# Order of quantization, weight rounding and late parameters in the gates stage of a four-layer kernel

**Profile.** The page is one execution under the profiler, slowest core; times in us unless marked ns, Lnnn a source line. Parts: engine busy times, 40 slices in busy tenths (PEclk is TensorE's granted clock), DMA queues, the critical chain, the costliest instruction groups (busy, mean ns, idle before and its releaser), DMA issues. The chain is left out here.

```text
span 927.0 us, 16881 instructions; the slowest of 8 cores (918.3 to 927.0 us)
## 1 busy us (share of the span) xinstructions
PE 683.0 (74%) x5282; PEld 349.5 (38%) x5297; DVE 660.0 (71%) x1373; ACT 541.0 (58%) x687; POOL 257.6 (28%) x246
## 2 busy tenths in 40 slices
PE   1233573145769999999975796899999998565886
PEld 0112332122536433333333384643333334334474
DVE  3676757886685899999617557589999971887632
ACT  5867863126833388777871633337777787254422
POOL 1121336345744004000002643310350000354443
PEclk9997778557979799999996997989999999778897
DMA  8994000021035101000003103410100000021000
GB/s 263 333 316 172 0 1 1 0 89 60 1 99 114 36 2 36 2 2 2 1 2 78 70 2 109 107 43 2 36 2 2 2 2 2 30 118 42 0 1 12
DMA packets 18469, 50.78 MB, mean 55 GB/s; under 512 B 3904, under 2 KB 10957, under 8 KB 15950
## 3 DMA queue, kind: packets, MB, share of 16 engines
q1 hardware_dynamic: 18376, 49.70, 17.2%
q10 hardware_dynamic: 8, 0.00, 0.0%
HBM read 45.16 MB, written 4.47 MB: 54 GB/s over the span
## 5 line engine op out<-in xcount | busy, mean ns | idle before, releaser
L2865 ACT ACTIVATE arena<-ps 128x1024 f32<-128x1024 f32 x256 | 247.6, 1022 | 76.4 <-PE ps L2719 75.9
L2813 DVE TENSOR_REDUCE arena<-ps 128x1 f32<-128x512 f32 x448 | 276.2, 684 | 13.9 <-PE ps L2689 11.9
L2735 PE MATMUL ps<-arena 128*32 128x256 f32 x2048 | 158.6, 390 | 3.4 <-ACT arena L2865 1.5
L2689 PE MATMUL ps<-arena 48*128 48x512 bf16 x480 | 155.2, 392 | 1.9 <-DVE arena L2810 1.6
L2719 PE MATMUL ps<-arena 49*128 49x512 bf16 x512 | 114.7, 381 | 4.8 <-ACT arena L2865 4.1
L2689 PEld LDWEIGHTS ps<-arena 48*128 48x128 bf16 x480 | 41.6, 94 | 121.2 <-issue 117.0
L2018 POOL TENSOR_TENSOR arena<-arena,neghalf 128x4 f32<-128x4 f32 (+1 forms) x12 | 16.9, 1406 | 239.7 <-DVE arena L1984 130.7
L162 ACT ACT_TABLE_LOAD x15 | 19.2, 1283 | 98.0 <-PEq L2205 21.4
L2152 PE MATMUL ps<-arena,w 128*128 128x512 bf16 (+1 forms) x236 | 60.3, 418 | 17.0 <-DVE arena L2144 14.1
L2735 PEld LDWEIGHTS ps<-arena 128*32 128x32 f32 x2048 | 43.4, 108 | 69.6 <-issue 64.2
L2651 POOL COPY arena<-arena 128x64 f32<-128x64 f32 x64 | 11.6, 236 | 168.2 <-PE ps L2735 167.9
(11 more groups left out here) (389 smaller groups left out, 1226.9 us busy)
## 6 DMA issues: line engine op xcount, KB each, us to landing
arena<-in_ada_w SPq DMA_DIRECT2D x6, 1536.0 KB, 23.1
arena<-in_w SPq DMA_DIRECT2D x7, 1024.0 KB, 11.4
arena<-qk SPq DMA_DIRECT2D x72, 64.0 KB, 2.3
qk<-arena SPq DMA_DIRECT2D x16, 256.0 KB, 2.4
arena<-in_cond_w SPq DMA_DIRECT2D x1, 3584.0 KB, 12.7
arena<-in_w SPq DMA_DIRECT2D x3, 768.0 KB, 8.1
arena<-in_w SPq DMA_DIRECT2D x1, 2048.0 KB, 24.8
arena<-in_ada_w SPq DMA_DIRECT2D x1, 1792.0 KB, 9.7
```

Source lines behind the costliest of these rows:

```text
L2689: return nc.tensor.matmul(m.ps[:, bank:bank + BANK], q_st[rows, s, j // 2, q * P:(q + 1) * P], k_st[rows, s, j // 2, half * BANK:(half + 1 ...
L2735: mm = nc.tensor.matmul(m.ps[32 * j:32 * j + 32, PV_BANK + cols.start:PV_BANK + cols.stop], v_st[:, h // 2 % 2, t, j, :], prob[:, step % S ...
L2813: nc.vector.tensor_reduce(maxes[:, h % 2, col, half:half + 1], m.ps[:, bank:bank + BANK], AX.X, ALU.max).then_inc(maxed.sem, 1)
L2865: nc.scalar.activation(prob[:, step % SLOTS, 2 * r:2 * r + 2, :].rearrange("p j n -> p (j n)"), m.ps[:, (2 + 2 * r) * BANK:(4 + 2 * r) * B ...
```

**Old kernel.**

| what | us |
|---|---|
| median of 3 runs | 924.21 |
| the profiled execution's own time | 928.51 |
| its span, slowest core (core 2) | 927.0 |
| spans of the eight cores | 918.3 to 927.0 |
| PE busy / DVE busy / ACT busy / POOL busy, whole span | 683.0 / 660.0 / 541.0 / 257.6 |
| the stage touched, on core 2 | about 81 to 143 |
| mean granted TensorE clock, core 2 | 0.881 |

**Computes.**

```python
def _act_quant(x):
    scale = 127.0 / jnp.clip(jnp.max(jnp.abs(x), axis=-1, keepdims=True), 1e-05)
    return jnp.clip(jnp.round(x * scale), -128, 127) / scale
def _weight_quant(w):
    scale = 1.0 / jnp.clip(jnp.mean(jnp.abs(w)), 1e-05)
    return jnp.clip(jnp.round(w * scale), -1, 1) / scale
def _bitlinear(x, w, nw, b=None):
    xn = x * jax.lax.rsqrt(jnp.mean(jnp.square(x), axis=-1, keepdims=True) + 1e-08) * nw
    return _act_quant(xn) @ _weight_quant(w).T  # (+ b)
...
mx = _layernorm(x) * (1 + sc_msa[:, None, :]) + s_msa[:, None, :]
i = _bitlinear(mx, wi, ni)
f = jax.nn.sigmoid(_bitlinear(mx, wf, nf))
i = jax.nn.silu(i) * (1 - f)
o = _hgrn_scan(i, f)
g = _bitlinear(mx, wg, ng)
o = _rmsnorm(o, gn, 1e-05) * jax.nn.silu(g)
```

**Patch.**

- On chunk 0 VectorE computes the variances, the first two of the three row maxima, and only then the scales of wo, up and down. GpSimd still weights the third rows.
- ScalarE shifts wo and the first half of up; GpSimd shifts the second half of up, and down. ScalarE takes all signs, that of down after the integers of chunk 0.
- On chunk 1 VectorE, not GpSimd, multiplies the third rows with their norm weights.
- Two rows of late parameters, not three, are computed between the chunks, five after. Their weights' sums use a bank of their own (the bank of a gate, read by then), and ScalarE takes these magnitudes ahead of the reads of the late rows.
- ScalarE applies Sigmoid first on chunk 1, and Silu after it.

```diff
@@ -746,6 +746,7 @@
         self.raw_in = dict(zip(W0, S(*(f"raw_in{i}" for i in range(len(W0))))))
         self.absum, self.sums_mm, self.scales, self.shifted, self.ternary = S(
             "w_absum", "w_sums_mm", "w_scales", "w_shifted", "rest_ternary")
+        self.shifted_far, = S("w_shifted_far")
         self.parts = [(i, at) for i, name in enumerate(W0_REST) for at in range(0, W0[name][1], self.SUM_COLS)]
         assert list(W0)[3:] == list(W0_REST)
 
@@ -779,18 +780,37 @@
         dve.wait_ge(*self.scales.upto(1))
         ch.mark(self.nc.vector.tensor_scalar(mean[:, 3:6], mean[:, 3:6], 1.0 / 127, None, ALU.mult))
 
-    def shift(self, act, name):
-        i, w = W0_REST.index(name), self.raw(name)
+    NEAR = [("wo", 0, 1), ("up", 0, 2)]
+    FAR = [("up", 1, 2), ("down", 0, 1)]
+
+    def piece(self, name, part, of):
+        n = W0[name][1] // of
+        return slice(part * n, (part + 1) * n)
+
+    def shift_near(self, act):
         act.wait_ge(*self.scales.upto(1))
-        self.nc.scalar.activation(w, w, ACT.Copy, scale=self.scale[:, i:i + 1], bias=MAGIC).then_inc(self.shifted.sem, 1)
-
-    def signs(self, act, name):
-        at, n = W0[name]
-        act.wait_ge(*self.shifted.upto(W0_REST.index(name) + 1))
-        self.nc.scalar.activation(self.m.w[:, at:at + n], self.raw(name), ACT.Sign, bias=self.m.unshift[:, :]).then_inc(self.ternary.sem, 1)
+        for name, part, of in self.NEAR:
+            i, w = W0_REST.index(name), self.raw(name)[:, self.piece(name, part, of)]
+            self.nc.scalar.activation(w, w, ACT.Copy, scale=self.scale[:, i:i + 1], bias=MAGIC).then_inc(self.shifted.sem, 1)
+
+    def shift_far(self, pool):
+        pool.wait_ge(*self.scales.upto(1))
+        for name, part, of in self.FAR:
+            i, w = W0_REST.index(name), self.raw(name)[:, self.piece(name, part, of)]
+            pool.tensor_scalar(w, w, self.scale[:, i:i + 1], MAGIC, ALU.mult, ALU.add).then_inc(self.shifted_far.sem, 1)
+
+    def signs(self, act, name, part, of):
+        if (name, part, of) in self.NEAR:
+            act.wait_ge(*self.shifted.upto(self.NEAR.index((name, part, of)) + 1))
+        else:
+            act.wait_ge(*self.shifted_far.upto(self.FAR.index((name, part, of)) + 1))
+        piece = self.piece(name, part, of)
+        at = W0[name][0]
+        self.nc.scalar.activation(self.m.w[:, at + piece.start:at + piece.stop], self.raw(name)[:, piece], ACT.Sign,
+                                  bias=self.m.unshift[:, :]).then_inc(self.ternary.sem, 1)
 
     def close(self, S):
-        S.close(w_absum=len(self.parts), w_sums_mm=1, w_scales=1, w_shifted=len(W0_REST))
+        S.close(w_absum=len(self.parts), w_sums_mm=1, w_scales=1, w_shifted=len(self.NEAR), w_shifted_far=len(self.FAR))
 
 
 class LaterParams:
@@ -1008,9 +1028,9 @@
 
 
 
-    BESIDE = 3
+    BESIDE = 2
     REST_SUMS = 5 * BANK
-    FILLS = [("rows", n) for n in range(6)] + [("row", j) for j in range(BESIDE)] + [("sums", 0)]
+    FILLS = [("rows", n) for n in range(6)] + [("row", j) for j in range(BESIDE)]
     FILLS += [("rows", n) for n in range(6, 12)] + [("row", j) for j in range(BESIDE, 7)]
     slot_of = {x: n for n, x in enumerate(FILLS)}
 
@@ -1022,7 +1042,7 @@
         n = slot_of[x] - 2
         if n >= 0:
             what, j = FILLS[n]
-            eng.wait_ge(*{"rows": ints_ready, "row": later.read, "sums": later.scales}[what].upto(j + 1))
+            eng.wait_ge(*{"rows": ints_ready, "row": later.read}[what].upto(j + 1))
 
     def rows_of(c):
         return u_of[:, 1 - c % 2]
@@ -1061,19 +1081,21 @@
                 for t in tiles:
                     mark(nc.vector.bn_aggr(mv[:, p, t, :], bn[:, p, t, :]))
                 settle()
-                if c == 0:
-                    rest.weight_scales(dve, REST_SUMS)
                 link(nc.vector.tensor_tensor(rec[:, p, 0, :], mv[:, p, :, 0], mv[:, p, :, 0], ALU.mult))
                 nc.vector.scalar_tensor_tensor(ve[:, p, :], rec[:, p, 0, :], 1e-8, mv[:, p, :, 1], ALU.add,
                                                ALU.add).then_inc(var_ready.sem, 1)
 
                 if c == 1:
-                    dve.wait_ge(*rest.ternary.upto(3))
+                    dve.wait_ge(*rest.ternary.upto(4))
                 if c >= 2:
                     dve.wait_ge(*turned.upto(6 * (c - 1)))
                 link(nc.vector.tensor_tensor(u[:, 0, :, :], mx[:, p, :, :], over_tiles(norm[0]), ALU.mult))
                 for w in range(3):
-                    if w:
+                    if w == 2 and c == 0:
+                        rest.weight_scales(dve, REST_SUMS)
+                    if w == 2 and c:
+                        link(nc.vector.tensor_tensor(u[:, 2, :, :], mx[:, p, :, :], over_tiles(norm[2]), ALU.mult))
+                    elif w:
                         dve.wait_ge(*weighted.upto(2 * c + w))
                     mark(nc.vector.tensor_reduce(am[:, p, w, :], u[:, w, :, :], AX.X, ALU.max, apply_absolute_value=True))
                 settle()
@@ -1093,7 +1115,7 @@
                             mark(last)
                     last.then_inc(quant_ready.sem, 1)
 
-            later.weight_scales(dve, fill_bank(("sums", 0)))
+            later.weight_scales(dve, REST_SUMS)
             for c in range(CH):
                 if c == CH - 1:
                     later.to_ternary(dve)
@@ -1108,7 +1130,7 @@
             def weigh(c, w):
                 pool.wait_ge(*film_ready.upto(c + 1))
                 if c == 1:
-                    pool.wait_ge(*rest.ternary.upto(3))
+                    pool.wait_ge(*rest.ternary.upto(4))
                 if c >= 2:
                     pool.wait_ge(*turned.upto(6 * (c - 1)))
                 pool.tensor_tensor(rows_of(c)[:, w, :, :], mx[:, c % 2, :, :], over_tiles(norm[w]), ALU.mult).then_inc(weighted.sem, 1)
@@ -1118,7 +1140,9 @@
                 weigh(c, 1)
                 pool.wait_ge(*var_ready.upto(c + 1))
                 pool.tensor_tensor(rstd[:, p, :], ve[:, p, :], m.neghalf[:, 0:CT], ALU.pow).then_inc(rstd_ready.sem, 1)
-                weigh(c, 2)
+                if c == 0:
+                    weigh(c, 2)
+                    rest.shift_far(pool)
             later.scaling(pool)
 
         @block.tensor
@@ -1142,6 +1166,7 @@
                 pe.wait_ge(*ints_ready.upto(6 * (c + 1)))
                 if c:
                     pe.wait_ge(*gates_read.upto(3 * CT * c))
+                    pe.wait_ge(*later.scales.upto(1))
                 for t in range(CT):
                     for w in range(3):
                         at = t * BANK + w * D if w < 2 else CT * BANK + t * D
@@ -1161,8 +1186,8 @@
             gates(0)
             pe.wait_ge(*later.w_in.upto(16))
             later_rows(range(BESIDE))
-            wait_free(pe, ("sums", 0))
-            later.sums(pe, fill_bank(("sums", 0)))
+            pe.wait_ge(*gates_read.upto(3 * CT))
+            later.sums(pe, REST_SUMS)
             turn(1)
             gates(1)
             later_rows(range(BESIDE, 7))
@@ -1184,28 +1209,27 @@
                     later.read_row(act, j, fill_bank(("row", j)))
 
             rest.magnitudes(act)
-            for name in ("wo", "up"):
-                rest.shift(act, name)
-            for name in ("wo", "up"):
-                rest.signs(act, name)
+            rest.shift_near(act)
+            for piece in rest.NEAR + rest.FAR[0:1]:
+                rest.signs(act, *piece)
             integers(0)
-            rest.shift(act, "down")
-            rest.signs(act, "down")
+            rest.signs(act, *rest.FAR[1])
+            gate_order = [(0, ACT.Silu, g.i), (2, ACT.Silu, g.g), (1, ACT.Sigmoid, g.f)]
             for c in range(CH):
-                for w, func, out in ((0, ACT.Silu, g.i), (2, ACT.Silu, g.g), (1, ACT.Sigmoid, g.f)):
+                for w, func, out in gate_order if c % 2 == 0 else gate_order[2:] + gate_order[0:2]:
                     for t in range(CT):
                         act.wait_ge(*gates_mm.upto(CT * c + (t if w < 2 else t // 2 * 2 + 1) + 1))
                         at = t * BANK + w * D if w < 2 else CT * BANK + t * D
                         nc.scalar.activation(out[:, c * CT + t, :], m.ps[:, at:at + D], func,
                                              scale=dq[:, c, w, t:t + 1]).then_inc(gates_read.sem, 1)
                 if c + 1 < CH:
+                    later.magnitudes(act)
                     later_reads(range(BESIDE))
-                    later.magnitudes(act)
                     integers(c + 1)
             later_reads(range(BESIDE, 7))
 
     S.close(var_ready=CH, rstd_ready=CH, quant_ready=3 * CH, turned=6 * CH, ints_ready=6 * CH, gates_mm=T,
-            gates_read=3 * T, film_ready=CH, weighted=2 * CH)
+            gates_read=3 * T, film_ready=CH, weighted=CH + 1)
     rest.close(S)
     return later
```

**Forecast.** The gates stage was taken as a serial chain in which ScalarE binds after chunk 0's earlier quantization; its last read moves from 142.8 to near 136.5, so 924.2 - 6.3 = 918 us, predicted between 915.0 and 922.0.

**Outcome.** The kernel now needs 0.51% less time.

The changed kernel took 919.78 us (median of 18 runs); the kernel before took 924.83 us (median of 18). The ratio is 0.9949, with an interval of 0.993 to 0.9968: about 4.7 us faster, between 3.0 and 6.5. The ratio leaves out one execution of the changed kernel, 953.73 us, in which the cores of one die ran at a lower clock (0.81 to 0.83) and took longer. The forecast was 918.0 us.

The account below looks back on a forecast made before the run.

Parts of the forecast that it names:

- a serial stage whose saving passes into the kernel: Gates stage: a serial chain over four engines; later stages move along unchanged, so the kernel saves 6.3 us.
- Quantization of chunk 0: VectorE, chunk 0: variances and two maxima fit into its 5.32 us idle time, so quantization comes about 4.9 us earlier.
- slow case: GpSimd's shift costs 7,086 ns and holds up VectorE's quantization by sharing memory access: 925 us; chance of slower 0.06.
- ScalarE binds next: Chunk 0: ScalarE's queue then limits; integers begin at 99.2 instead of 102.40 us, down's sign done at 106.4, not 111.5.
- GpSimd's cost: GpSimd's shifts of 2,048 columns take 2.25 us, both done before the signs want them.
- Chunk 1's turn: Chunk 1's turn, at 125.07 behind three late rows and the sums, could start near 116.5: 8.6 us earlier.
- a fifth late row: Stage end: a fifth late row of 2.75 us now follows the gates, counted against the gains.
- Sigmoid first: ScalarE, chunk 1's gates: Sigmoid before Silu saves about 0.6 us of table load.
- VectorE's own third multiplication on chunk 1: Chunk 1: VectorE weighting the third rows itself saves another microsecond.

**Why the prediction came out right, and where its terms were off.**

The main cause is that the gates stage became 5.5 us shorter (62.98 to 57.47 us, median of the eight cores), by quantizing chunk 0 ahead of the other weights' scales and by moving a part of their shifts to GpSimd. Chunk 0's integers then begin 2.8 us earlier in the stage, ScalarE no longer has down's shift of 1.99 us behind them, and the last sign, for which chunk 1's rows wait, ends 4.9 us earlier (25.9 us into the stage instead of 30.8, medians). The kernel became 4.7 us faster (3.0 to 6.5), which agrees with the stage's 5.5. With the scales put back ahead of the variances the stage was 4.5 us longer and the kernel no faster than before (ratio 1.0005); with all shifts on ScalarE the stage was 3.0 us longer (kernel ratio 0.9959). The two add to more than 5.5 because they depend on each other: with the scales first, GpSimd's shifts come behind its third rows, hold up VectorE's small operations there as well, and chunk 0 is quantized 2.0 us later than in the kernel before.

**The direction and the time.** 918.0 us was forecast, from 6.3 us saved; 919.78 was measured. The mechanism of a serial stage whose saving passes into the kernel held as far as the intervals tell. The stage gave 5.5 us instead of 6.3. The forecast gave a chance of 0.68 to more than 0.5% faster; the ratio is 0.51%, with an interval of 0.32 to 0.70, so the measurement lies on that line.

**Quantization of chunk 0, forecast 4.9 us earlier.** It was 2.8 us earlier (16.59 us into the stage instead of 19.39 on core 2). This term was mis-sized. Two VectorE operations of 12 columns took 0.56 and 1.86 us where they had taken 0.17, and each ended when one of GpSimd's two shifts ended (94.69 beside about 94.67, and 96.65 beside about 96.65 us, at 1.97 us for each shift from 92.70). With the shifts left out both took 0.17 us again and quantization began 2.1 us earlier. The prediction had kept this collision for its slow case, and charged nothing for it in the sum. This is the exclusive lock that the Trainium skill describes in SBUF — State Buffer, "SBUF: two separate sides": VectorE operations with two SBUF inputs or in a two-port mode and GpSimd operations take a shared pair of ports for a whole instruction. The trace agrees with it in the times above; it doesn't show in which mode the second of the two, with one tensor input, ran. The one-input reduction of 1,024 columns beside the same shift took its usual 1.22 us.

**ScalarE binds next.** The prediction let ScalarE's shifts and signs, and not VectorE, set when chunk 0's integers begin, 3.2 us earlier than before. This was nearly so: they began 2.8 us earlier, 19.1 us into the stage, 0.6 us after ScalarE was free. So most of the 2.1 us that the collision cost was hidden behind ScalarE's signs, and leaving out GpSimd's shifts made the integers begin 0.7 us earlier and the stage 0.8 us shorter. That is as much as the sum had too much (6.3 against 5.5), but the match is in part chance: at chunk 1's quantization only 0.3 us of the 0.8 were there, and why the rest came up in chunk 1's turn wasn't tried. With all shifts on ScalarE, quantization began as early as with the shifts left out, and the integers began later (19.9 us).

**GpSimd's cost.** 2.25 us for 2,048 columns was forecast, and 1.97 measured (3.93 for two). The case for a slower kernel rested on a slow form of 7,086 ns, which didn't occur. That form writes bf16, and the new shifts write f32; the trace of the kernel before has the latter too, at 1,894 ns:

```profile
L2166 POOL TENSOR_SCALAR arena<-arena 128x2048 f32<-128x2048 f32 x2 | 3.8, 1894 | 0.3 <-POOL w L2167 0.3
```

**Chunk 1's turn, 8.6 us earlier, and a fifth late row against it.** The turn came 7.7 us earlier on core 2. But the prediction never asked what the new order of the late parameters gives by itself, and listed the turn as a gain. It gives nothing: put alone into the kernel before it started the turn 2.4 us earlier and left the stage at 62.97 us. Put back to the old order in the changed kernel it made the stage 1.1 us shorter, 56.36 us; in the kernel's time (918.99 against 919.78 us) that difference is within the noise. The fifth row's 2.75 us (127.11 to 129.86) stand behind the gates' products, where TensorE has no wait that they could fill; ahead of the turn the third row's product had ended before VectorE's quantized rows were there. The sum had counted the fifth row, so this didn't spoil the time; what was missed is that the order is a loss. The gain comes from chunk 0, with small parts from the two steps below.

**Sigmoid first, and VectorE's own third multiplication on chunk 1.** Neither was tried by itself, but the traces bound both. From down's sign to chunk 1's quantization VectorE took 9.94 us on every core before, with 2.06 us of waiting for GpSimd's third rows in it, and 9.21 to 9.22 after: 0.7 us, where the prediction had said another microsecond. From chunk 1's first gate product to the next stage the two kernels with five late rows behind the gates took 14.32 us with Silu first and 13.88 with Sigmoid first, and the two with four rows 11.34 and 11.05 (medians): 0.3 to 0.4 us, where 0.6 was forecast. Both terms were a little too large.

**What stays open.** The attention stage of layer 1 took 192.7 us or more on all eight cores of the profiled execution before and 187.7 to 187.8 on six of eight after. It is not tied to the gates stage's length: the kernel before with the new late order alone, whose stage is as long as before, had 187.9 to 188.0 us on five cores, and the change with the old late order, whose stage is the shortest of all kernels here, had 191.1 to 192.4 us on all eight. The time to compare is therefore the median of many runs. What sets it on a given core wasn't tried. Whether a part of the kernel's 4.7 us comes from outside the gates stage stays open too: with 4.48 us of copies added at the stage's end the kernel took 923.08 us, near the 923.5 that the stage alone would give, but its ratio to the kernel before on the same chip (0.9926, 0.9871 to 0.9981) lies below the 0.9986 that would go with it.

**What to carry to other kernels.**

Look first for an engine that idles for a result that its next operations don't need, and put those operations into the gap: with the rest of the change in place, that alone made the stage of 62.98 us 2.5 us shorter, moving shifts to a free engine alone 1.0, and both together 5.5. Work moved to GpSimd can stop VectorE for a whole GpSimd instruction even when VectorE's own operation has 12 columns, so place it beside reductions, which took their usual time here, or where VectorE idles; that shorter GpSimd instructions would help is an idea that wasn't tried. Before moving work from ahead of a wait to behind it, ask what ends the stage: here 2.4 us gained at the wait were paid with a row of 2.75 us at the end, where nothing hid it.

**What the runs showed of the hardware.**

The windows of layer 1's attention stage on core 2, before and after. The columns are start and end, length, the busy time of TensorE's matmuls, its weight loads, VectorE, ScalarE and GpSimd (instructions in brackets), the granted clock, the DMA share and GB/s.

```profile
289.79:482.47 192.68, 184.98 (x1709) 68.93 (x1709) 154.00 (x281) 142.88 (x163) 21.79 (x39) 0.96 0.07 15
```

```profile
284.78:472.60 187.82, 179.85 (x1709) 66.40 (x1709) 153.25 (x281) 142.99 (x164) 21.78 (x39) 1.00 0.06 16
```

With the same 1,709 matmuls, TensorE's granted clock averaged 0.96 of full speed in the longer one and 1.00 in the shorter. Core 7 of the same execution after took 192.45 us at 0.96. So cores that run the same program differ by 5 us in one stage, which is as much as the whole change brought.

A switch of ScalarE's tables costs about 2.66 us, load and drain together, by the Trainium skill (ScalarE: Activation LUTs, "What ACT_TABLE_LOAD costs"). This trace shows less: Silu's first read began 1.29 us after the load began (127.77 to 129.06), and the load began 0.02 us after the last Sigmoid read ended, so the switch took the 1.28 us of the load and no more. The measurement decides here.
